# Half-batch LSTM steps begun inside the first stage, and rows begun inside the graph stage

**Profiler page.** One profiled execution on the slowest core, in us unless ns is written; L12 is line 12 of the kernel. 1 busy time (PEld: TensorE's weight loads), 2 busy tenths in 40 slices (PEclk: granted clock), 3 DMA queues, 4 the chain that ended last, 5 costly groups with the idle time before them and its releaser, 6 DMA issues. The chain is left out here.

```text
span 493.5 us, 7445 instructions
## 1 busy us (share of the span) xinstructions
PE 457.0 (93%) x2410; PEld 388.5 (79%) x2410; DVE 373.7 (76%) x762; ACT 311.0 (63%) x446; POOL 96.9 (20%) x103
## 2 busy tenths in 40 slices
PE   5999996899999999999999999995589999998992
PEld 4998896777777877878899777774478888888991
DVE  3677778359877867866787787646899999688885
ACT  4766673389567576555565554445778885725897
POOL 4445554100000000000001122101132323133420
PEclk9999998599999999999999999999599999989997
DMA  6522120000000000000000000000221210000223
GB/s 201 184 65 63 44 62 3 0 1 0 1 0 0 1 1 1 1 0 1 0 1 1 0 1 1 0 1 1 64 85 44 65 43 0 2 2 11 95 104 130
DMA packets 8442, 15.83 MB, mean 32 GB/s; under 512 B 1504, under 2 KB 1888, under 8 KB 8160
## 3 DMA queue, kind: packets, MB, share of 16 engines
q1 hardware_dynamic: 8352, 15.49, 9.7%
q0 software_dynamic: 64, 0.00, 0.0%
HBM read 11.29 MB, written 4.19 MB: 31 GB/s over the span
## 5 line engine op out<-in xcount | busy, mean ns | idle before, releaser
L564 ACT ACTIVATE gate<-ps,bias_gate 128x1024 f32<-128x1024 f32 (+1 forms) x115 | 119.2, 1087 | 52.2 <-PE ps L1008 51.0
L1008 PE MATMUL ps<-hT_hi,wl_hi 128*128 128x512 f32 (+1 forms) x230 | 73.0, 400 | 1.4 <-ACT hT_hi L525 1.4
L1008 PE MATMUL ps<-hT_hi,wl_lo 128*128 128x512 f32 (+1 forms) x230 | 72.7, 398 | 0.0
L1008 PE MATMUL ps<-hT_lo,wl_hi 128*128 128x512 f32 (+1 forms) x230 | 68.8, 398 | 0.0
L813 DVE TENSOR_TENSOR gate<-gate,tanh_c 128x1024 f32<-128x1024 f32 (+1 forms) x31 | 39.1, 1261 | 37.1 <-ACT tanh_c L541 36.8
L451 POOL TENSOR_TENSOR h_whole<-hT_hi,hT_lo 128x1024 f32<-128x1024 f32 x6 | 15.0, 2508 | 231.2 <-PE ps L1008 231.2
L1008 PEld LDWEIGHTS ps<-hT_hi,wl_hi 128*128 128x128 f32 x230 | 43.4, 191 | 12.1 <-issue 1.7
L1008 PEld LDWEIGHTS ps<-hT_hi,wl_lo 128*128 128x128 f32 x230 | 43.5, 190 | 10.8
L1008 PEld LDWEIGHTS ps<-hT_lo,wl_hi 128*128 128x128 f32 x230 | 43.3, 190 | 10.9
L541 ACT ACTIVATE tanh_c<-cell 128x1024 f32<-128x1024 f32 (+1 forms) x24 | 24.5, 1022 | 38.0 <-DVE cell L778 21.0
L1008 PE MATMUL ps<-h_rec_hi,wl_hi 128*128 128x512 f32 (+1 forms) x128 | 38.5, 382 | 0.1
(11 more groups left out here) (156 smaller groups left out, 968.1 us busy)
## 6 DMA issues: line engine op xcount, KB each, us to landing
xs<-in_x SPq DMA_DIRECT2D x32, 256.0 KB, 2.6
out<-res SPq DMA_DIRECT2D x14, 256.0 KB, 2.0
wl_raw<-in_WihT SPq DMA_DIRECT2D x1, 1024.0 KB, 5.1
wl_raw<-in_WhhT SPq DMA_DIRECT2D x1, 1024.0 KB, 4.9
out<-res_last SPq DMA_DIRECT2D x2, 256.0 KB, 2.0
adjT_raw<-in_adjT SPq DMA_DIRECT2D x1, 256.0 KB, 2.8
layers_raw<-in_layers SPq DMA_DIRECT2D x1, 192.5 KB, 3.7
lin_raw<-in_linear SPq DMA_DIRECT2D x1, 192.0 KB, 2.3
```

The costliest lines, as they stand in the source:

```text
L564: nc.scalar.activation(flat(gate[g][par], nw), ps[:, 2 * g:2 * g + 2, 0:nw * HB], GATE_FUNC[g], bias=bias_gate[:, p - 1, r:r + 1]).then_in ...
L1008: return nc.tensor.matmul(out_, lhsT, rhs, start=start, stop=stop, skip_group_check=True)
```

**Starting point.**

| what | value |
| --- | --- |
| time, median of 3 | 496.27 us |
| the profiled execution's own time | 495.5 us |
| its span in the trace | 493.5 us |
| PE (TensorE) busy | 457.0 us, 93% |
| DVE (VectorE) busy | 373.7 us, 76% |
| ACT (ScalarE) busy | 311.0 us, 63% |
| POOL (GpSimd) busy | 96.9 us, 20% |
| mean granted TensorE clock | 0.958 |

**Reference program.**

```python
# block 1
h = relu(adj @ (x @ Wg0 + bg0))
h = relu(adj @ (h @ Wg1 + bg1))
for p in 1..4:                       # windows of p nodes, an LSTM over each
    nw = 256 // p
    wins = h[:, :nw * p].reshape(32 * nw, p, 128)
    h[:, p - 1 : nw * p : p] = lstm_last(Wih[p - 1], Whh[p - 1], wins)   # only the last state is kept
x1 = layernorm(x + h)
# block 2: attention over edges, 4 heads
Xq, Xv = x1 @ W_lin.T, x1 @ W_val.T
e = (leaky_relu(Xq[:, src] + Xq[:, dst]) * a).sum(-1) + log(adj[src, dst] + 1e-8)
attn = softmax of e over the edges of each source
Y = segment_sum(attn * Xv[:, dst], src)
out = layernorm(x1 + Y @ W_out.T)
```

**Modification.** The jobs with windows of one node cover 64 nodes of one half of the batch instead of 32 nodes of both halves, so that the first two steps need only the first eight pairs. Gates of the first three steps are issued between the last iterations of the first stage. The edge ordering on VectorE is spread over three iterations, and its matmuls write other banks. In the graph stage ScalarE's copy `h_pair` is gone: the transposes read `h_whole` itself, with a stride. Two of four normalizations of a pair move from VectorE to ScalarE, with a shift worked out by GpSimd. The first softmax moves up by one iteration, and `joined` runs row iteration `i - 19` after graph iteration `i`, with the second softmax inside the rows. The loops of the graph stage are written out.

```diff
+    JOBS = {1: [[(64 * t, 32, h), (64 * t + 32, 32, h)] for t, h in ((0, 0), (1, 0), (0, 1), (1, 1), (2, 0), (2, 1), (3, 0), (3, 1))]}
+    for p, sizes in ((2, (32, 32, 32, 32)), (3, (32, 32, 21)), (4, (32, 32))):
+        JOBS[p] = [[(sum(sizes[:j]), nw, h) for h in range(2)] for j, nw in enumerate(sizes)]
...
+    def joined(eng, n, graph_last, rows_last, head, graph, rows):
+
+        for i in range(n + graph_last):
+            graph(i, i % 2)
+            if i >= ROWS_AT:
+                rows(i - ROWS_AT, (i - ROWS_AT) % 2)
+        first = n + graph_last - ROWS_AT
+        for r in range(first, head):
+            rows(r, r % 2)
+        stages(eng, n, rows_last, head, rows, done=head)
...
-    SCORES_AT = NK
-    SHIFT_AT = NK + 1
+    ACT_GROUPS = 2
+    ROWS_AT = NK + 3
+    SCORES_AT = NK - 1
+    SHIFT_AT = NK
...
@@ POOL, graph
+            if valid(i - 1):
+
+                pool.wait_ge(rstd_ready, i)
+                ge(pool, x1_scalar, i - 2)
+                for g in range(ACT_GROUPS):
+                    last = nc.gpsimd.tensor_scalar(shift[1 - par][:, g:g + 1], mv[1 - par][:, g, 0:1], rstd[1 - par][:, g:g + 1], -1.0,
+                                                   ALU.mult, ALU.mult)
+                last.then_inc(g_shift, 1)
...
@@ ACT, start of the LSTM steps
+        first(NK, 0)
+        first(NK + 1, 1)
         act.wait_ge(bias_ready, 1)
+        activate(0, GATE_I)
+        first(NK + 2, 0)
+        first(NK + 3, 1)
+        act.wait_ge(graph_dve, ENDS_AT)
+        activate(0, GATE_G)
+        activate(1, GATE_I)
...
@@ ACT, graph
-            if valid(i + 2):
-                pair_of(i + 2, par)
...
+            if valid(i - 1):
+
+                act.wait_ge(g_shift, i)
+                for g in range(ACT_GROUPS):
+                    last = nc.scalar.activation(x1[:, i - 1, g, :], y[1 - par][:, g, :], ACT.Identity,
+                                                bias=shift[1 - par][:, g:g + 1], scale=rstd[1 - par][:, g:g + 1])
+                last.then_inc(x1_scalar, 1)
...
@@ DVE, first
-            if isinstance(i, int) and i == NK + 1:
-                edge_order()
...
+            for at, part in ((NK - 1, edges_below), (NK, edge_ranks), (NK + 1, edge_order)):
+                if isinstance(i, int) and i == at:
+                    part()
...
@@ DVE, rows
+            for at, part in ((3, row_scores), (4, maxima), (5, exp_sums), (6, reciprocals), (6, weights)):
+                if isinstance(i, int) and i == at:
+                    part(1)
...
@@ PE, start of the LSTM steps
-        for n, st in enumerate(STEPS):
-            gates(n, st)
...
+        first(NK, 0)
+        pe.wait_ge(z_split, NK)
+        pe.wait_ge(h2_split, NK // 2)
+        pe.wait_ge(wl_split, 2)
+        gate_of(0, GATE_I)
+        first(NK + 1, 1)
+        sorted_ends()
+        first(NK + 2, 0)
+        pe.wait_ge(h1_sum, NK)
+        gate_of(0, GATE_G)
+        gate_of(1, GATE_I)
+        gate_of(1, GATE_G)
+        pe.wait_ge(h2_split, NK)
+        gate_of(0, GATE_O)
+        gate_of(2, GATE_I)
+        gate_of(1, GATE_O)
+        gate_of(2, GATE_G)
+        gate_of(2, GATE_O)
+        pe.wait_ge(wl_split, NK)
+        pe.wait_ge(graph_dve, ENDS_AT)
+        for n in range(EARLY, NS):
+            gates(n, STEPS[n])
...
@@ PE, graph
-            pe.wait_ge(hp_ready, j + 1)
...
-                    last = nc.tensor.transpose(ps_t[:, c:c + P], h_pair[par][:, b, t * P:(t + 1) * P], ident[:, :])
+                    last = nc.tensor.transpose(ps_t[:, c:c + P], h_whole[:, t * P:(t + 1) * P, bass.ds(j * 2 + b, 1)].rearrange("f t b -> f (t b)"), ident[:, :])
...
-        stages(pe, NK, 7, 10, graph, ahead=1)
-
-        turn_scores(1)
...
+        joined(pe, NK, 7, 3, 8, graph, rows)
```

More of the change, by code:

```diff
@@ L36, with lstm_steps @@
 SLOT = {(2, 0): 0, (2, 1): 1, (2, 2): 2, (2, 3): 1, (3, 0): 0, (3, 1): 2, (3, 2): 0, (4, 0): 1, (4, 1): 2}
-def lstm_steps(T, skips, job_windows):
-    starts = {}
+def lstm_steps(T, skips, jobs):
+    spans = {}
     for p in range(1, skips + 1):
[L43 to L48, removed]
+        for job, parts in enumerate(jobs[p]):
+            spans[p, job] = {(t, h) for w0, nw, h in parts for t in range(w0 * p, (w0 + nw) * p)}
+        assert sum(len(spans[p, job]) for job in range(len(jobs[p]))) == 2 * (T // p) * p
+    assert sorted(ORDER) == sorted((p, j, s) for p, j in spans for s in range(p))
     steps, full, kept = [], 0, 0
     for p, job, s in ORDER:
-        w0, nw = starts[p, job]
+        parts = jobs[p][job]
         final = p == skips and s == p - 1
         kept += not final
-        steps.append(dict(p=p, job=job, s=s, w0=w0, nw=nw, slot=SLOT.get((p, job)), t0=w0 * p, t1=(w0 + nw) * p,
+        steps.append(dict(p=p, job=job, s=s, parts=parts, nw=parts[0][1], slot=SLOT.get((p, job)), span=spans[p, job],
                           full=full, final=final, kept=kept))
@@ L59, in lstm_steps @@
     for n, st in enumerate(steps):
-        below = [m for m, o in enumerate(steps) if o["s"] == o["p"] - 1 and o["p"] < st["p"] and o["t0"] < st["t1"] and st["t0"] < o["t1"]]
+        below = [m for m, o in enumerate(steps) if o["s"] == o["p"] - 1 and o["p"] < st["p"] and o["span"] & st["span"]]
         assert all(m < n for m in below)
@@ L165, in build @@
     cell = [sb("lstm", f"cell{i}", [P, 2, 512]) for i in range(3)]
-    gate = [[sb("lstm", f"gate{g}_{i}", [P, 2, 512]) for i in range(2)] for g in range(4)]
     tanh_c = [sb("lstm", f"tanh_c{i}", [P, 2, 512]) for i in range(2)]
+    gate = [[None, None] for g in range(4)]
+    for g in (GATE_F, GATE_O, GATE_G, GATE_I):
+        for i in (1, 0):
+            gate[g][i] = sb("lstm", f"gate{g}_{i}", [P, 2, 512])
     stacks["lstm"].close()
@@ L208, in build @@
     stacks["rows"].close()
+    stacks["graph"].close()
     stacks["edges"].close()
@@ L270, in every_other, with stages @@
         return 16 * (j // 2 + 1) if isinstance(j, int) else j * 8 + (16 - 8 * par)
-    def stages(eng, n, last, head, body, ahead=0):
-        for i in range(head):
+    def stages(eng, n, last, head, body, ahead=0, done=0):
+        for i in range(done, head):
             body(i, i % 2)
@@ L281, in stages, with straight, banks @@
             body(i, i % 2)
+    def straight(n, last, body):
+        for i in range(n + last):
+            body(i, i % 2)
+    def joined(eng, n, graph_last, rows_last, head, graph, rows):
[7 more added lines that the diff above has]
+        stages(eng, n, rows_last, head, rows, done=head)
     def valid(j, n=NK):
         return not isinstance(j, int) or 0 <= j < n
-    def halves(view, w0, nw, s):
-        return [view[:, bass.ds(w0, nw), s, h * HB:(h + 1) * HB] for h in range(2)]
+    def banks(view, st):
+        return [view[:, bass.ds(w0, nw), st["s"], h * HB:(h + 1) * HB] for w0, nw, h in st["parts"]]
     def windows(t, p):
@@ L320, in build @@
     SOFT_ATTN = [n + ET for n in SOFT_WEIGHT]
+    EARLY = 3
+    assert all(STEPS[n]["p"] == 1 for n in range(EARLY)) and all(h == 0 for n in range(2) for w0, nw, h in STEPS[n]["parts"])
     GATHER_STEPS, SCATTER_STEP, PEN_STEP, LIN_STEP = (19, 22), 25, 28, 29
@@ L416, in first @@
                 nc.gpsimd.tensor_tensor(wlo[:, c], raw[:, c], whi[:, c].bitcast(F32), ALU.subtract).then_inc(wl_split, 1)
-        stages(pool, NK, 0, 6, first)
+        stages(pool, NK - 2, 0, 6, first)
         keys = [0]
@@ L436, in _ @@
         assert keys[0] == KEYS
-        for i in range(NK, NK + 4):
+        for i in range(NK - 2, NK + 4):
             first(i, i % 2)
@@ L526, in first @@
                                      ps_h2[par].rearrange("f (b t) -> f b t", b=2), ACT.Relu).then_inc(h2_high, 1)
-        stages(act, NK, 4, 6, first)
+        stages(act, NK, 0, 6, first)
         def tanh_cell(m):
@@ L540, in tanh_cell, with activate @@
             act.wait_ge(c_ready, m + 1)
-            nc.scalar.activation(flat(tanh_c[par], st["nw"]), flat(cell_of(st, par), st["nw"]), ACT.Tanh).then_inc(tanh_ready, 1)
-        act.wait_ge(bias_ready, 1)
-        for n, st in enumerate(STEPS):
-            p, s, nw, par = st["p"], st["s"], st["nw"], n % 2
+            nc.scalar.activation(flat(tanh_c[par], st), flat(cell_of(st, par), st), ACT.Tanh).then_inc(tanh_ready, 1)
+        def activate(n, g):
+            st, par = STEPS[n], n % 2
+            act.wait_ge(gate_ps[g], (st["full"] if g == GATE_F else n) + 1)
+            if g == GATE_O and n > 1:
+                ge(act, h_split, STEPS[n - 2]["kept"])
+                if STEPS[n - 2]["final"]:
+                    act.wait_ge(last_h, 1)
+            elif g != GATE_O:
+                ge(act, c_ready, n - 1)
+                if g == GATE_G:
+                    ge(act, tanh_ready, n - 1)
+            r = GATE_ROW[g]
+            nc.scalar.activation(flat(gate[g][par], st), ps[:, 2 * g:2 * g + len(st["parts"]), 0:st["nw"] * HB], GATE_FUNC[g],
+                                 bias=bias_gate[:, st["p"] - 1, r:r + 1]).then_inc(gate_sb[g], 1)
```

(136 more changed lines are left out.)

83 lines of the change are left out of this document (28 added, 55 removed).

**After the run.** Faster: a run takes 0.61% less time than it did.

The changed kernel takes 492.15 us, the median of 7 runs (490.76 to 493.57); the kernel before, on the same chips, 495.38 us (494.26 to 496.45). The ratio is 0.9939, with a 95% interval of 0.9921 to 0.9957: faster by 0.6%, where 483.5 us had been forecast. The profiled execution took 490.76 us, with a span of 488.9 us (before: 493.5 us). It is the fastest of the seven, so its gain in the trace (4.6 us of span) is larger than that of the medians (3.2 us).

A forecast was written before the change was run, and what follows sets the result against it. The kernel was taken as bound by TensorE, the gain being its idle time and low clock at three seams: 8 + 2 + 3 = 13 us, so 496.3 - 13 = 483.3 us. Predicted 483.5 us, range 478 to 490.

The forecast's parts named there:

- First seam: End of the first stage, 82 to 94 us: idle time and low clock recovered, slow recurrent start included, 8 us.
- Second seam: Recurrent part to graph stage: ScalarE's two pair copies go, two of four normalizations move to ScalarE; gap stays; 2 us.
- Third seam: Graph stage to rows: rows begun three graph iterations early fill TensorE idle and save clock, second softmax competing for VectorE; 3 us.
- The way to the other side: Graph-stage transposes: 128-byte stride makes sets three and a half times as long, 24 us, kernel near 507 us; slower 0.07.

**Why the prediction was wrong.**

The forecast was 13 us: 8 us at the end of the first stage, 2 us between LSTM steps and graph stage, 3 us between graph stage and rows. Measured were 3.2 us (495.38 to 492.15). In the trace the three came to 3.40, 2.75 and -1.47 us. So two terms of the sum failed, by about as much: the first by 4.6 us and the third by 4.5 us.

**First seam: the 8 us came, and more than half was lost again at a wait that the change made.** This is the main cause of the shortfall that a run shows: taking the wait away gave 4.65 us back. TensorE filled the stage's end at full clock, and after four LSTM steps it stood 8.2 us ahead (104.45 against 112.63 us). But a one-node job (an LSTM step on windows of one node) of the new layout holds 64 nodes of half of the batches, so the first two-node step, which needs 64 nodes of all batches, now waits for jobs 0 and 2 instead of 0 and 1. Between job 2 and that step there is one other step, where there were two. TensorE waited 2.77 us for the state of job 2, its clock then fell to 1.2 GHz (granted clock 0.50 from 108 to 111 us, pairs of matmuls at 1.05 us instead of 0.64), and the twelve matmuls from 107.22 to 111.71 us took 4.49 us where some 2.9 us at the pace of the pairs after (0.48 us from one to the next) would have done: 4.4 us together. With one more one-node job put before that step, the wait and the low clock went, the LSTM steps ended 4.65 us sooner, 8.05 us ahead of the kernel before, and the kernel took 485.69 us, 6.5 us below the changed kernel's median (4.6 us by the ratios to the kernel before). So the 8 us were there to be had, and the prediction's step that failed is to take them as kept: it expected "the clock to stay up here and the seam to give 8 us", and didn't follow the new layout to the first step that reads it. The diff shows both, the jobs' new form and an order of steps left as it was.

Half of that wait was ScalarE's. The cell of step 2 was ready at 101.93 us, but its tanh stood in ScalarE's program behind two gate activations of the next step and began at 104.06 us. With the tanh moved ahead of the second of them, the wait fell to 1.33 us, the clock held there, and the LSTM steps ended 2.28 us sooner; the kernel took 490.32 us, which is not clear of the changed kernel's noise. The Trainium skill, in "Perfetto Trace Analysis", section "Tensor Engine Instruction (MATMUL, LD_WEIGHTS)", says that ScalarE, VectorE and GpSimd are strict first-in, first-out queues. The trace agrees: the tanh ran at 104.06 us, behind those two activations, although its input had been there for 2.1 us.

**Second seam: 2 us forecast, 2.75 us came.** ScalarE's two copies, 2.04 us together, were to go, and VectorE's lighter share was to help the fill. The first transposes start 4.54 us after the last LSTM matmul ended, where it was 5.08 us: the gap is only 0.54 us shorter. In the fill behind it VectorE's additions `y` follow each other in 2.58 us (347.23 to 349.81) where it was 3.36 (352.66 to 356.02); the other 2.21 us came behind the gap, though no run takes these edits apart. The gap and the low clock stayed, as forecast (the 5 in the clock's line).

**Third seam: 3 us forecast, nothing gained.** From the last value product to the last output product it was 49.31 us before and 50.78 us after. The step that failed here is that rows begun early fill 2 us of TensorE's idle time and save 1 to 1.5 us of clock, with VectorE as a discount. VectorE was the limit: from 436.28 to 450.06 us the chain that ended last is VectorE's alone, row operations and second softmax in turn, and from scores to weights the softmax took 16.14 us. Rows 8 and after can't start without its weights, and TensorE ran out of rows and idled 2.46 us before them, then ran at half clock from 452 to 456 us. Four runs bear on it. With the rows begun only after the graph stage the scores came 3.48 us sooner, the weights at the same time, and the kernel took 491.98 us: the early rows bring nothing, within the noise. With TensorE's transposes of the weights one row later, the wait moved to the scatter product of row 8 (493.85 us): TensorE's order wasn't it. With the second softmax whole between the stages it took 8.67 us, the stretch to the last output product 49.10 us, and the kernel 490.07 us. That last difference (2.1 us by medians, 1.3 by ratios) is not clear of the noise. And with the one-node job more as the only edit, which changes nothing at this seam, the stretch took 49.56 us: TensorE idled the same 2.46 us, but the clock around and behind that wait was 0.77 and 0.81 in two windows of 4 us, where the changed kernel has 0.66 and 0.50. So 1.22 of the 1.47 us lost went with the clock, and a net loss by the spread softmax is not shown. That the 3 us did not come is shown: no trace of the changed kernel or of an edit of it has this stretch under 49.10 us.

**The way to the other side did not happen.** The transposes read the states with a stride of 128 bytes as stationary operand; the forecast priced a kernel of 507 us if each set of four took three and a half times as long, a factor that no row had given. Loads of `h_whole` took longer than those of `h_pair`, by the tiles' own rows, the first of the profile before, the others of the profile after (duration in ns, min/median/max):

```profile
L1127 PEld LDWEIGHTS ps<-ident,h_pair x64: 138/140/231, 345.5 to 407.8; 128*128 128x128 f32 x64
...
L1198 PEld LDWEIGHTS ps<-ident,h_whole x64: 185/191/231, 341.6 to 400.8; 128*128 128x128 f32 x64
L1198 PE MATMUL ps<-ident,h_whole x64: 270/274/480, 341.6 to 400.9; 128*128 128x128 f32 x64
```

The median load was 140 ns before and the median matmul 273 ns: the load grew by 51 ns, the matmul over it by 1, and a set of four stayed at 0.60 us. The Trainium skill, in "SBUF — State Buffer", section "Door 1: The DMA port swizzle", says that an access that crosses to a new 16-byte line of the memory pays a penalty. The rise agrees with that, but no run shows the stride to be its cause: loads from the contiguous tile `yt` have a median of 192 ns in the same profile. What is shown is that the 51 ns are hidden behind the matmuls here.

**What to carry to other kernels.**

When work is cut in another shape so that it can start early, look for the first consumer of the new shape, and count the steps between it and the last piece that it needs: here more than half of the time won at the start was lost there, because the order of steps stayed. Idle time of one engine is room only if the engine that ended the wait has room too; read the chain of waits of the stretch, not the busy share of the engine that idles.

**What the runs showed of the hardware.**

The clock's fall after the same pattern of idle time is not the same in every execution. The windows of the changed kernel and, below, of the one with the transposes of the second softmax's weights later, which runs the same program up to here and is 0.45 us ahead:

```profile
420.00:424.00 4.00, 3.04 (x24) 2.65 (x23) 3.86 (x8) 2.15 (x4) 0.04 (x1) 1.00 0.00 0
424.00:428.00 4.00, 4.00 (x31) 3.74 (x31) 1.57 (x2) 1.72 (x3) 2.01 (x2) 1.00 0.01 4
```

```profile
420.00:424.00 4.00, 3.04 (x23) 2.64 (x22) 3.86 (x7) 2.15 (x4) 0.49 (x1) 1.00 0.00 0
424.00:428.00 4.00, 4.00 (x21) 3.81 (x20) 1.12 (x2) 1.17 (x2) 1.56 (x2) 0.59 0.02 4
```

TensorE is busy 3.04 us of 4 in both, with the same longest wait of 0.96 us for the first softmax's weights, and then runs at full clock in the one and at 0.59 in the other, whose last value product ends at 430.58 us instead of 428.31, 2.27 us later. The kernel with the tanh moved had the same fall, to 0.50. The Trainium skill, in "TensorE: Matmul & The Clock Gate", Part 1 ("The HAM clock gate"), says that the number of matmuls at the low clock at a kernel's start varies between runs of the same kernel; the traces here show a like difference at a stretch of short waits inside a kernel. It may be some of the spread of the changed kernel's times, 490.76 to 493.57 us, whose mean clocks ran from 0.963 to 0.972; no second trace of it shows that.
